# Narrow matmuls moved into units, and the first key projection by context tile, in a two-layer transformer kernel

## The chip, the cores and the metric

The kernel runs on all 8 cores of one Trainium2 chip, each core with one element of the batch and all weights. The time is that of the device for one execution, in microseconds of the slowest core. The reference and the kernel compute in float32; the kernel splits every weight and activation into a high and a low part and multiplies in three passes.

## What is computed

Two transformer blocks run one after the other on x (8, 224, 512), with a context of 750 rows of 512 and a condition vector. Each block has self-attention, cross-attention on the context and a feed-forward of 2048; 16 heads of 32. The first block rotates queries and keys (RoPE). Cut to the first block:

```python
xn = _adaln(x, noise_emb, ln1_w, ln1_b)
q, k, v = jnp.split(xn @ qkv_w.T, 3, axis=-1)
x = x + _attn(_rope(q), _rope(k), v) @ sa_out_w.T
xn = _adaln(x, noise_emb, ln2_w, ln2_b)
q = _rope(xn @ q_w.T)
k = _rope(context @ k_w.T)          # the key projection of the context
v = context @ v_w.T                 # its value projection
x = x + _attn(q, k, v) @ ca_out_w.T
xn = _adaln(x, noise_emb, ln3_w, ln3_b)
x = x + gelu(xn @ ffn_w1.T + ffn_b1) @ ffn_w2.T + ffn_b2
```

The second block has the same shape, with gates, biases and a normalised context, and ends with the last feed-forward.

## The kernel before

The six phases p = 0 to 5 are self-attention, cross-attention and feed-forward of layer 0 and of layer 1. The order of work of each engine is a string of letters in `ORDER` (line 108), one letter for a unit; `queues` (line 173) says what the letters stand for. TensorE's own order has 605 units. `BANK_TABLE` (line 138) gives each unit one of eight PSUM banks. In the TensorE program, `claim` (line 623) waits until the last user of the bank is done with it, and returns the bank.

The context arrives transposed in six tiles of 125 columns. For each, ScalarE makes the high part `ch` (line 1118) and VectorE the low part `cl` (line 916, unit cxl). A key unit (`fc`, letter F) multiplies one group of key weights (four groups) with half of the context columns, 374 or 376, in 12 matmuls (four contraction steps of three passes, lines 67 to 69, in `three_passes`). It waits for the last context tile that its half touches, then for the weights, then claims its bank. A value unit (`vc`, letter V) has 12 matmuls of 512 columns, one context tile each. The units f are projections of the block itself (12 matmuls of 224 columns), u the first matrix of a feed-forward (the same shape), dn its second.

The units z are empty: they multiply the constant `selector` with itself into a bank whose content nobody reads. Before the first scores (the flag `scored`), such a unit issues two narrow matmuls, 32 rows by 32 columns of weights on 448 columns (line 802); after it, one wide matmul, 128 by 128 on 448 (line 799). The beginning of TensorE's order is `FzzzzFzFzFzVzVzVzxVzxVzfzfzfzfzkkFz`: first key unit, four empty units, second key unit, one empty unit, and so on. There are 17 empty units before the scores. In the last feed-forward (p = 5) there are none from its first unit u on; eight stand before the transposes x of phase 5 and four behind them.

Of the kernel before, what the change touches and what calls it, by code (L numbers as in the profile page):

```python
# [25 lines left out]
NC = 750  # L26
# [68 lines left out]
def ctx_stream():  # L95
# [15 lines left out]
wwwwwwwLLwLLLLwwLLLLLLwwwwCwwwwwwwLLLLLLLLLwwwwwLwLbLwwwwwwwwwwZwwwwwwbLLLZwLLLwwwwwwwwwwwwwwwbwwwwwwwwwwwwOO  # L111
""",
    PE="""
FzzzzFzFzFzVzVzVzxVzxVzfzfzfzfzkkFzkkFmmmmVkkkkfmmtfsfftFFssskmmkkktvsvtmmmmsskskkkatmmmtmssattsssssszaayyyyzzzzzzzzzzzxzxzzzfffkkmmmmmmmzzkkmmmmmmmmf
tmmmmsmmstmmmmsssssmsmsasmsmmmkmsamtmtmmmksamssmskmmsssassmmssmsmmmmtmkmammmmtmmamsmsmsmmmssmsssmatssstsssaasssssssasXssXXaaXXXyyyyFFxxFuuuzzDuuDuDDDu
uuDDuDuDDuuDuFDuuDDDDVVxxFfffkkkkfmfkmkkmmvkttmmfmsmsvsskkkttffmkmsssmmakkstkkFmtmsmmssgtsatssassVayyyyVVxxVffkfmmkkmmkmmmmFmmmmmmmFtmmfmtmsmmsmsssmms
mmssmammssmsksmmamtkmmmmmmatmsmmssmssmmsmmsaksssssmamtmkmmmsstamsmssmmmssmmamtmsmsmsssatssasssssssasssaayyyygzzzzzzzzxxzzzzuuuuDDuuDDuuDDuuuDDDuuDuDDu
uDDDD
# [17 lines left out]
)  # L136

BANK_TABLE = """
012345671234610365041635410340457451725173651730517635713142402640246402634507260374216503721607523607572436015723604157236045213670213676074261037426
103276103270631267310267350167350136740515607345160741605461054630154623015460231546023150426135406135046135046130614723056147256456726726726372063204  # L140
562035617035276135621705316725136072130625730623157041237051237012570325736251073624103625713062574130657413067412560475102467501627345126735246173524
6173524671352647315273471523471510472315407253410753410753417503417503175624037562403724503672456721456
"""

WL_ENGINES = "VVPPPPPPPPPPPPPPVVPPPPPPPPPPPPVVVPVPPVVPPVVVVVPVVPVPVVVVPPVPPPPPPVPPPVPPPPPPPPPPPPPPPPVVVPVPPPPVPVPVPVPPPVVPPVPP"
# [27 lines left out]
def queues():  # L173
# [175 lines left out]
def program(nc, io):  # L349
    with ExitStack() as ctx:  # L350
# [271 lines left out]
        def _(pe):  # L622
            def claim(e, i=0):
                for free in bank_free(e, i):
                    pe.wait_ge(*free)
                return bank(e, i)

            pe.wait_ge(s.const, CONSTS)
            scored = False
            for e in events["PE"]:  # L630
                kind = e[0]
                if kind == "x":
# [14 lines left out]
                    mm.then_inc(s.ctx_full, 1)  # L647
                elif kind == "f":
                    _, p, g, kd = e
                    pe.wait_ge(*chunk_ready(e))  # L650
                    to = claim(e)
                    hi, lo = split_chunk(e)
                    for k in range(KT):
                        if k % 2 == 0:
# [14 lines left out]
                    mm.then_inc(s.k_full, 1)  # L669
                elif kind == "fc":  # L670
                    _, layer, g, i = e
                    pe.wait_ge(s.ctx_lo, at(("cxl", layer, 3 * i + 2)))
                    pe.wait_ge(*ctx_chunk_ready(("fc", layer, g)))
                    to = claim(e)
                    c0, c1 = KCOLS[i]
                    hi, lo = ctx_chunk(("fc", layer, g))
                    for k in range(KT):
                        c = slice(k * P, (k + 1) * P)
                        mm = three_passes(pe, to[:, 0:c1 - c0], hi[:, c], lo[:, c], ch[:, k, c0:c1], cl[:, k, c0:c1], k == 0, k == KT - 1)
                    mm.then_inc(s.fc_full, 1)  # L680
                elif kind == "vc":
                    _, layer, i = e
                    pe.wait_ge(s.ctx_lo, at(("cxl", layer, i)))
                    to = claim(e)
                    c = slice(i * CP, (i + 1) * CP)
                    for k in range(KT):
                        if i == 0:
# [61 lines left out]
                elif kind == "s":  # L749
                    _, p, g, c, j = e  # L750
                    cross = p % 3 == 1
                    kp, keys = (CP, kstc) if cross else (TP, kst)
                    scored = True
                    if c == 0 and j % 2 == 0:
                        pe.wait_ge(s.shift_free, at(("to", p, g, j // 2)))
                    to = claim(e)
# [5 lines left out]
                elif kind == "a":  # L762

                    _, p, g, c = e
                    cross = p % 3 == 1
                    tiles, kp, vals = (CT, CP, values[p // 3]) if cross else (TT, TP, vts)
                    if cross:
                        pe.wait_ge(s.vc_out, at(("vco", p // 3, 2 * c + 1)))
                    elif g == 0:
                        pe.wait_ge(s.v_out, at(("vo", p, TT - 1)))  # L770
                    pe.wait_ge(s.s_free, at(("se", p, g, c, HG - 1)))
                    to = claim(e) if c == 0 else bank(("a", p, g, 0))
                    for k in range(2):
                        kt = 2 * c + k
                        for j in range(HG):
                            h = g * HG + j
                            pe.matmul(to[HD * j:HD * (j + 1), 0:N], vals[0:kp, kt, HD * h:HD * (h + 1)], probs(p, g, c)[:, j, k, :],  # L777
                                      start=(kt == 0), stop=(kt == tiles - 1))
                        for j in range(HG):
                            mm = pe.matmul(to[HD * j:HD * (j + 1), N:2 * N], ones[0:kp, 0:HD], probs(p, g, c)[:, j, k, :],  # L780
                                           start=False, stop=(kt == tiles - 1), skip_group_check=True)
                    mm.then_inc(s.av_done, 1)
                elif kind == "u":
                    _, p, f = e
                    pe.wait_ge(*chunk_ready(e))
                    to = claim(e)
                    hi, lo = split_chunk(e)
                    for k in range(KT):
                        if k % 2 == 0:
                            pe.wait_ge(*x_ready(p, k // 2))  # L790
                        c = slice(k * P, (k + 1) * P)
                        mm = three_passes(pe, to[:, 0:N], hi[:, c], lo[:, c], xh[:, k, :], xl[:, k, :], k == 0, k == KT - 1)
                    mm.then_inc(s.u_full, 1)
                elif kind == "z":

                    pe.wait_ge(s.act_const, PICKS)
                    to = claim(e)
                    if scored:
                        pe.matmul(to[:, 0:2 * 7 * HD], selector[:, 0:P], selector[:], start=True, stop=True)
                    else:  # L800
                        for _ in range(2):
                            pe.matmul(to[0:HD, 0:2 * 7 * HD], selector[0:HD, 0:HD], selector[0:HD, :], start=True, stop=True)  # L802
                elif kind == "dn":
                    _, p, f = e
                    pe.wait_ge(s.g_lo, at(("ul", p, f)))
                    pe.wait_ge(*chunk_ready(e))
                    hi, lo = split_chunk(e)
                    for i in range(TT):
                        to = claim(e, i) if f == 0 else bank(("dn", p, 0), i)
                        c = slice(i * TP, (i + 1) * TP)  # L810
                        three_passes(pe, to[0:TP, :], hh[:, f % HS, c], hl[:, f % HS, c], hi, lo, f == 0, f == FC - 1).then_inc(s.dn_done, 1)
# [540 lines left out]
```

## Time and profile before

| | us |
|---|---|
| median of the 2 runs shown | 435.22 (432.69 to 437.75) |
| profiled execution | 433.89 |
| its span on the slowest core, core 0 | 432.0 |
| spans of the eight cores | 424.8 to 432.0 |
| TensorE busy on core 0 | 401.5 (93%) |
| VectorE, ScalarE, GpSimd busy | 326.0, 268.7, 134.3 |

The span runs from the first to the last instruction of a core; the device time of the same execution is 1.9 us longer. Busy TensorE isn't TensorE at its peak: a matmul's record begins when it starts and overlaps the next one, so the pace of a run of matmuls is read from the distance between their starts. The timeline gives the start and the time of each instruction, and merges equal neighbours (x8).

### The profile page before, as it was taken

To read this page: it belongs to the slowest core of one execution; us is meant where nothing else is said; L and a number is where in the kernel's file an instruction comes from. 1 tells how busy PE (TensorE), PEld (TensorE's weight loads), DVE (VectorE), ACT (ScalarE), POOL (GpSimd) and SP (SyncE) were. 2 spreads that over 40 slices of the span, in tenths; PEclk is the share of its full clock that TensorE was granted. 3 is DMA by queue.
4 is the path that set the end of the run, shared out by engine and by line. 5 is a ranking of instruction groups with operands and counts; after the bars stand their busy time and mean duration, and the time that the engine had idled before them with its cause. 6 is when DMAs were issued, how large, how long until landed. Compare 5 with 4: busy or idle time off the path is not lost.

```text
span 432.0 us, 9064 instructions; the slowest of 8 cores (424.8 to 432.0 us)
## 1 busy us (share of the span) xinstructions
PE 401.5 (93%) x3194; PEld 321.8 (75%) x3194; DVE 326.0 (75%) x776; ACT 268.7 (62%) x551; POOL 134.3 (31%) x135
## 2 busy tenths in 40 slices
PE   0999999999789999999889999999999999979995
PEld 0676789776656777789769788887888777768893
DVE  2476789999997999877468778897789977546463
ACT  6333477685167788647565569877287677357660
POOL 3211454014211058051324264005255100227470
PEclk9999999999996999999999999999999999999999
DMA  7938834595946740037998885550493600326641
GB/s 202 319 110 213 236 112 118 162 271 144 271 131 178 153 127 3 5 94 181 228 275 241 197 243 142 174 196 26 98 246 104 157 2 2 91 61 193 171 122 42
DMA packets 33211, 65.23 MB, mean 151 GB/s; under 512 B 4272, under 2 KB 5040, under 8 KB 33168
## 3 DMA queue, kind: packets, MB, share of 16 engines
q1 hardware_dynamic: 33168, 64.67, 54.4%
q8 instruction: 26, 0.43, 0.4%
q14 instruction: 17, 0.14, 0.2%
HBM read 56.51 MB, written 3.53 MB: 139 GB/s over the span
## 4 chain that ended last, share of the span: by engine, by line
PE 77%; DVE 10%; DMA 5%; issue 3%; ACT 2%; POOL 1%; SPq 1%; DVEq 0%; ACTq 0%
PE ps L67 16%; PE ps L69 14%; PE ps L68 14%; PE ps L759 6%; PE ps L777 6%; PE ps L780 5%; PE ps L732 5%; DMA sb_raw<-main 3%; PE ps L802 2%; DVE sb_shift L1003 2%; PE ps L667 2%; PE ps L747 2%; PE ps L736 1%; DMA sb_kstc<-sb_srck 1%; DVE sb_res L1067 1%
## 5 line engine op out<-in xcount | busy, mean ns | idle before, releaser
L1235 POOL TENSOR_TENSOR sb_w_lo_parts<-sb_raw,sb_w_hi_parts 128x512 fp32r<-128x512 f32 x76 | 99.9, 1335 | 216.1 <-ACT sb_w_hi_parts L1088 216.1
L1088 ACT ACTIVATE sb_w_hi_parts<-sb_raw 128x512 fp32r<-128x512 f32 x112 | 66.1, 627 | 22.8 <-DMA sb_raw<-main 19.6
L1179 ACT ACTIVATE sb_pt<-ps 125x448 f32<-125x448 f32 (+1 forms) x128 | 61.4, 548 | 15.3 <-PE ps L759 11.3
L67 PE MATMUL ps<-sb_xh,sb_w_hi_parts 128*128 128x224 f32 x224 | 62.3, 278 | 4.6 <-POOL sb_xl L1258 2.6
L1003 DVE TENSOR_REDUCE sb_shift<-ps 112x1 f32<-112x376 f32 x128 | 61.5, 540 | 6.6 <-PE ps L732 6.3
L69 PE MATMUL ps<-sb_xh,sb_w_lo_parts 128*128 128x224 f32 x224 | 61.4, 274 | 0.0
L68 PE MATMUL ps<-sb_xl,sb_w_hi_parts 128*128 128x224 f32 x224 | 61.3, 274 | 0.0
L67 PEld LDWEIGHTS ps<-sb_xh,sb_w_hi_parts 128*128 128x128 f32 x224 | 42.9, 191 | 8.8 <-issue 5.9
L759 PE MATMUL ps<-sb_qst,sb_kstc 99*125 99x224 f32 (+1 forms) x256 | 43.0, 288 | 0.4 <-ACT sb_pt L1179 0.4
L68 PEld LDWEIGHTS ps<-sb_xl,sb_w_hi_parts 128*128 128x128 f32 x224 | 42.9, 192 | 0.7
L827 DVE TENSOR_TENSOR sb_w_lo_parts<-sb_raw,sb_w_hi_parts 128x512 fp32r<-128x512 f32 x36 | 28.1, 790 | 20.0 <-ACT sb_w_hi_parts L1088 19.9
L69 PEld LDWEIGHTS ps<-sb_xh,sb_w_lo_parts 128*128 128x128 f32 x224 | 43.0, 192 | 0.0
L759 PEld LDWEIGHTS ps<-sb_qst,sb_kstc 99*125 99x125 f32 (+1 forms) x256 | 36.7, 192 | 5.4 <-issue 1.9
L732 PE MATMUL ps<-sb_kstc,sb_qst 96*112 96x376 f32 x128 | 37.2, 363 | 1.1 <-ACT sb_qst L1156 0.5
L780 PE MATMUL ps<-sb_pt,sb_ones 125*32 125x224 f32 (+1 forms) x512 | 37.6, 360 | 0.1
L67 PE MATMUL ps<-sb_ch,sb_cw_hi_parts 128*128 128x374 f32 (+1 forms) x64 | 23.7, 370 | 11.8 <-DVE sb_cl L916 11.8
L1171 ACT ACTIVATE sb_qst<-ps 3x448 fp32r<-3x448 f32 x32 | 16.9, 536 | 18.5 <-PE ps L747 18.1
L67 PE MATMUL ps<-sb_w_hi_parts,sb_qst 128*112 128x512 f32 x64 | 25.4, 396 | 1.8 <-DVE sb_qst L1052 1.8
L732 PEld LDWEIGHTS ps<-sb_kstc,sb_qst 96*112 96x112 f32 x128 | 20.9, 177 | 8.1 <-issue 6.0
L1035 DVE RECIPROCAL sb_rec<-ps 128x224 f32<-128x224 f32 x16 | 24.8, 1550 | 2.7 <-PE ps L780 2.7
L68 PE MATMUL ps<-sb_w_lo_parts,sb_qst 128*112 128x512 f32 x64 | 25.3, 395 | 0.0
L69 PE MATMUL ps<-sb_w_hi_parts,sb_qst 128*112 128x512 f32 x64 | 25.2, 394 | 0.0
(134 smaller groups left out, 883.6 us busy)
## 6 DMA issues: line engine op xcount, KB each, us to landing
sb_raw<-main SPq DMA_DIRECT2D x160, 256.0 KB, 4.8
sb_kstc<-sb_srck SPq DMA_DIRECT2D x48, 93.8 KB, 3.2
sb_kstc<-kflat SPq DMA_DIRECT2D x12, 375.0 KB, 7.3
sb_raw<-ctxw SPq DMA_DIRECT2D x16, 256.0 KB, 6.8
kflat<-sb_srck SPq DMA_DIRECT2D x4, 750.0 KB, 6.1
sb_ctx_raw<-ctx SPq DMA_DIRECT2D x2, 768.0 KB, 9.2
sb_ctx_raw<-ctxt SPq DMA_DIRECT2D x6, 250.0 KB, 6.7
sb_row_bias<-rows SPq DMA_DIRECT2D x4, 256.0 KB, 5.9
```

What stands on the lines that cost most here:

```text
L67: pe.matmul(out, a_hi, b_hi, start=first, stop=False)
L68: pe.matmul(out, a_hi, b_lo, start=False, stop=False)
L69: return pe.matmul(out, a_lo, b_hi, start=False, stop=last)
L732: mm = pe.matmul(to[0:TP, 0:HALF], qst[0:STACK, g % 2, j, q * TP:(q + 1) * TP], kstc[0:STACK, g % 3, j, c0:c0 + HALF], start=True, stop=True)
L759: mm = pe.matmul(to[0:kp, k * N:(k + 1) * N], keys[0:STACKM, g % (3 if cross else 2), j, kt * kp:(kt + 1) * kp], qst[0:STACKM, g % 2, j, : ...
L777: pe.matmul(to[HD * j:HD * (j + 1), 0:N], vals[0:kp, kt, HD * h:HD * (h + 1)], probs(p, g, c)[:, j, k, :], start=(kt == 0), stop=(kt == ti ...
L780: mm = pe.matmul(to[HD * j:HD * (j + 1), N:2 * N], ones[0:kp, 0:HD], probs(p, g, c)[:, j, k, :], start=False, stop=(kt == tiles - 1), skip ...
L827: dve.tensor_tensor(lo, raw(i), f32(hi), ALU.subtract).then_inc(s.w_lo_dve, 1)
L1003: dve.tensor_reduce(shift[:, u // 4, u // 2 % 2, to:to + 1], b[0:TP, 0:HALF], AX.X, ALU.max).then_inc(s.max_free, 1)
L1088: act.activation(split_chunk(c)[0], raw(i), ACT.Copy).then_inc(s.w_hi, 1)
L1179: act.activation(probs(p, g, c)[:, j, :, :], bank(("s", p, g, c, j))[0:kp, 0:2 * N].rearrange("p (a n) -> p a n", a=2), ACT.Exp, scale=SCA ...
L1235: pool.tensor_tensor(lo, raw(i), f32(hi), ALU.subtract).then_inc(s.w_lo_pool, 1)
```

## The change

- The first key unit pair, layer 0 and group 0, goes by context tile: in place of 12 matmuls on 374 (376) columns, three times 12 on 124 to 126 columns, each dozen after a wait for its own tile.
- A new function `pause` issues narrow matmuls inside a unit, in the unit's own bank, after the claim and before the waits for data. How many is said by `narrow`: two in the key units (0, 0, 1), (0, 1, 0) and (0, 1, 1), two in each of the six value units of layer 0, one in each of the projections f of phase 0 with g below 2 (four units), two in each of the first four u of phase 5, one in each of the next four.
- The empty units before the scores go from 17 to 3, all three behind the first key unit; an empty unit now always issues one wide matmul. The other units keep their order; TensorE's order has 591.
- In f, fc, vc and u the claim of the bank comes before the waits for data.
- The bank table is new. The orders of the other engines are unchanged.

```diff
+KPARTS = (((0, 0, 124), (1, 124, 250), (2, 250, 374)), ((3, 374, 500), (4, 500, 624), (5, 624, NC)))
...
-FzzzzFzFzFzVzVzVzxVzxVzfzfzfzfzkkFzkkFmmmmVkkkkfmmtfsfftFFssskmmkkktvsvtmmmmsskskkkatmmmtmssattsssssszaayyyyzzzzzzzzzzzxzxzzzfffkkmmmmmmmzzkkmmmmmmmmf
+FzzzFFFVVVxVxVffffkkFkkFmmmmVkkkkfmmtfsfftFFssskmmkkktvsvtmmmmsskskkkatmmmtmssattsssssszaayyyyzzzzzzzzzzzxzxzzzfffkkmmmmmmmzzkkmmmmmmmmftmmmmsmmstmmmm
...
+def narrow(e):
+
+    if e[:2] in (("fc", 0), ("vc", 0)):
+        return 2 if e[0] == "vc" or (e[2] < 2 and e[2:] != (0, 0)) else 0
+    if e[:2] == ("f", 0):
+        return int(e[2] < 2)
+    if e[:2] == ("u", 5):
+        return 2 if e[2] < 4 else int(e[2] < 8)
+    return 0
...
+            def pause(e, to):
+                if narrow(e):
+                    pe.wait_ge(s.act_const, PICKS)
+                for _ in range(narrow(e)):
+                    pe.matmul(to[0:HD, 0:2 * 7 * HD], selector[0:HD, 0:HD], selector[0:HD, :], start=True, stop=True)
...
                 elif kind == "fc":
                     _, layer, g, i = e
-                    pe.wait_ge(s.ctx_lo, at(("cxl", layer, 3 * i + 2)))
+                    to = claim(e)
+                    pause(e, to)
                     pe.wait_ge(*ctx_chunk_ready(("fc", layer, g)))
-                    to = claim(e)
-                    c0, c1 = KCOLS[i]
                     hi, lo = ctx_chunk(("fc", layer, g))
-                    for k in range(KT):
-                        c = slice(k * P, (k + 1) * P)
-                        mm = three_passes(pe, to[:, 0:c1 - c0], hi[:, c], lo[:, c], ch[:, k, c0:c1], cl[:, k, c0:c1], k == 0, k == KT - 1)
+                    c0 = KCOLS[i][0]
+                    for tile, c1, c2 in KPARTS[i] if (layer, g) == (0, 0) else [(3 * i + 2, *KCOLS[i])]:
+                        pe.wait_ge(s.ctx_lo, at(("cxl", layer, tile)))
+                        for k in range(KT):
+                            c = slice(k * P, (k + 1) * P)
+                            mm = three_passes(pe, to[:, c1 - c0:c2 - c0], hi[:, c], lo[:, c], ch[:, k, c1:c2], cl[:, k, c1:c2], k == 0, k == KT - 1)
                     mm.then_inc(s.fc_full, 1)
...
                 elif kind == "u":
                     _, p, f = e
+                    to = claim(e)
+                    pause(e, to)
                     pe.wait_ge(*chunk_ready(e))
-                    to = claim(e)
...
                 elif kind == "z":
 
                     pe.wait_ge(s.act_const, PICKS)
-                    to = claim(e)
-                    if scored:
-                        pe.matmul(to[:, 0:2 * 7 * HD], selector[:, 0:P], selector[:], start=True, stop=True)
-                    else:
-                        for _ in range(2):
-                            pe.matmul(to[0:HD, 0:2 * 7 * HD], selector[0:HD, 0:HD], selector[0:HD, :], start=True, stop=True)
+                    pe.matmul(claim(e)[:, 0:2 * 7 * HD], selector[:, 0:P], selector[:], start=True, stop=True)
```

## Rows read from the trace of the kernel before

**Rows 1.** The page: the chain that ended last, by engine.

```profile
PE 77%; DVE 10%; DMA 5%; issue 3%; ACT 2%; POOL 1%; SPq 1%; DVEq 0%; ACTq 0%
```

**Rows 2.** Spans and mean granted clock of three of the cores.

```profile
core 0: 432.0 us, clock 0.990
...
core 3: 431.0 us, clock 0.977
...
core 6: 424.8 us, clock 0.997
```

**Rows 3.** Timeline of TensorE, core 0: start, us, line, out<-in, shapes, count.

```profile
11.78 0.65 PE L67 MATMUL ps<-sb_ch,sb_cw_hi_parts 128*128 128x374 f32 x1 [11.78 <-DVE sb_cl L916]
...
15.34 0.51 PE L69 MATMUL ps<-sb_ch,sb_cw_lo_parts 128*128 128x374 f32 x1
15.79 3.19 PE L802 MATMUL ps<-sb_selector 32*32 32x448 f32 x8
18.91 0.68 PE L67 MATMUL ps<-sb_ch,sb_cw_hi_parts 128*128 128x376 f32 x1
...
25.81 0.33 PE L69 MATMUL ps<-sb_ch,sb_cw_lo_parts 128*128 128x374 f32 x1
```

**Rows 4.** The same timeline on core 3.

```profile
15.43 1.81 PE L802 MATMUL ps<-sb_selector 32*32 32x448 f32 x8
17.17 0.44 PE L67 MATMUL ps<-sb_ch,sb_cw_hi_parts 128*128 128x376 f32 x1
...
21.94 0.33 PE L69 MATMUL ps<-sb_ch,sb_cw_lo_parts 128*128 128x374 f32 x1
```

**Rows 5.** The same timeline on core 1, third and fourth key unit.

```profile
22.63 0.52 PE L69 MATMUL ps<-sb_ch,sb_cw_lo_parts 128*128 128x376 f32 x1
...
24.43 0.52 PE L68 MATMUL ps<-sb_cl,sb_cw_hi_parts 128*128 128x374 f32 x1
...
27.55 0.51 PE L69 MATMUL ps<-sb_ch,sb_cw_lo_parts 128*128 128x374 f32 x1
...
28.83 0.33 PE L68 MATMUL ps<-sb_cl,sb_cw_hi_parts 128*128 128x376 f32 x1
```

**Rows 6.** The same timeline, second block's transposes: core 1, then core 6.

```profile
112.45 0.41 PE L639 MATMUL ps<-sb_ident,sb_xa 112*128 112x112 f32 x2 [0.82 <-DVE sb_xa L874]
...
106.01 0.41 PE L639 MATMUL ps<-sb_ident,sb_xa 112*128 112x112 f32 x2 [0.82 <-DVE sb_xa L874]
```

**Rows 7.** A window of core 3: length, PE, PEld, DVE, ACT, POOL busy, PEclk, DMA.

```profile
93.00:96.00 3.00, 3.00 (x33) 1.72 (x26) 0.55 (x2) 0.28 (x1) 0.00 (x0) 0.50 1.02 326
```

**Rows 8.** A window of core 0, last feed-forward, the same columns.

```profile
384.00:424.00 40.00, 40.00 (x271) 35.22 (x270) 19.46 (x31) 27.75 (x57) 21.37 (x15) 1.00 0.50 145
```

**Rows 9.** Line 916 on core 0: ns min/median/max, first and last start.

```profile
L916 DVE TENSOR_TENSOR sb_cl<-sb_ctx_raw,sb_ch x6: 667/674/1755, 8.7 to 14.1; 128x500 fp32r<-128x500 f32 x6
```

**Rows 10.** Timeline of TensorE, core 0: first four units of the last feed-forward.

```profile
383.03 0.34 PE L67 MATMUL ps<-sb_xh,sb_w_hi_parts 128*128 128x224 f32 x1 [1.33 <-POOL sb_xl L1258]
...
388.35 0.27 PE L69 MATMUL ps<-sb_xh,sb_w_lo_parts 128*128 128x224 f32 x1
```

**Rows 11.** Timeline of TensorE, core 0: short matmuls, and what follows.

```profile
72.38 0.36 PE L747 MATMUL ps<-sb_ident_bf,sb_shift 112*99 112x112 bf16 x4
72.56 0.42 PE L67 MATMUL ps<-sb_ch,sb_cw_hi_parts 128*128 128x374 f32 x1
...
179.33 1.50 PE L646 MATMUL ps<-sb_ident,sb_ctx_raw 125*128 125x125 f32 x12
180.58 0.47 PE L67 MATMUL ps<-sb_w_hi_parts,sb_xh 128*112 128x512 f32 x1
```

**Rows 12.** Timeline of TensorE, core 0: a pair of narrow matmuls between projections.

```profile
48.88 0.27 PE L69 MATMUL ps<-sb_xh,sb_w_lo_parts 128*128 128x224 f32 x1
49.08 0.59 PE L802 MATMUL ps<-sb_selector 32*32 32x448 f32 x2
...
49.80 0.28 PE L68 MATMUL ps<-sb_xl,sb_w_hi_parts 128*128 128x224 f32 x1
```

More of the change, by code:

```diff
@@ L113 @@
     PE="""
-FzzzzFzFzFzVzVzVzxVzxVzfzfzfzfzkkFzkkFmmmmVkkkkfmmtfsfftFFssskmmkkktvsvtmmmmsskskkkatmmmtmssattsssssszaayyyyzzzzzzzzzzzxzxzzzfffkkmmmmmmmzzkkmmmmmmmmf
[L115 to L118, printed above, removed]
+FzzzFFFVVVxVxVffffkkFkkFmmmmVkkkkfmmtfsfftFFssskmmkkktvsvtmmmmsskskkkatmmmtmssattsssssszaayyyyzzzzzzzzzzzxzxzzzfffkkmmmmmmmzzkkmmmmmmmmftmmmmsmmstmmmm
+sssssmsmsasmsmmmkmsamtmtmmmksamssmskmmsssassmmssmsmmmmtmkmammmmtmmamsmsmsmmmssmsssmatssstsssaasssssssasXssXXaaXXXyyyyFFxxFuuuzzDuuDuDDDuuuDDuDuDDuuDuF
+DuuDDDDVVxxFfffkkkkfmfkmkkmmvkttmmfmsmsvsskkkttffmkmsssmmakkstkkFmtmsmmssgtsatssassVayyyyVVxxVffkfmmkkmmkmmmmFmmmmmmmFtmmfmtmsmmsmsssmmsmmssmammssmsks
+mmamtkmmmmmmatmsmmssmssmmsmmsaksssssmamtmkmmmsstamsmssmmmssmmamtmsmsmsssatssasssssssasssaayyyygzzzzzzzzxxzzzzuuuuDDuuDDuuDDuuuDDDuuDuDDuuDDDD
 """,
@@ L138 @@
 BANK_TABLE = """
[L139 to L142, printed above, removed]
+012345671230471234015021602376023460273620305154175415754173564217432510764321074261374262153740621374506213745610372410372742517043251704312704312473
+017230417236407236403725460674235607425074657046573406571340657413065741306451703654703645703645703470521346705216756721721721732147314567143670243612
+703671024630721603742103471623471306245013246013240162431623716042371504371620347162503476250347250167452604157264071235601723615702361570236157203617
+52306123520613520604521306542163504263504263502643502643026715432671543215643721567210567
 """
@@ L626, in claim @@
                 return bank(e, i)
+            def pause(e, to):
[3 more added lines that the diff above has]
+                    pe.matmul(to[0:HD, 0:2 * 7 * HD], selector[0:HD, 0:HD], selector[0:HD, :], start=True, stop=True)
             pe.wait_ge(s.const, CONSTS)
-            scored = False
             for e in events["PE"]:
@@ L682, in _ @@
                     _, layer, i = e
+                    to = claim(e)
+                    pause(e, to)
                     pe.wait_ge(s.ctx_lo, at(("cxl", layer, i)))
-                    to = claim(e)
                     c = slice(i * CP, (i + 1) * CP)
@@ L752, in _ @@
                     kp, keys = (CP, kstc) if cross else (TP, kst)
-                    scored = True
                     if c == 0 and j % 2 == 0:
@@ L784, in _ @@
                     _, p, f = e
+                    to = claim(e)
+                    pause(e, to)
                     pe.wait_ge(*chunk_ready(e))
-                    to = claim(e)
                     hi, lo = split_chunk(e)
@@ L796, in _ @@
                     pe.wait_ge(s.act_const, PICKS)
-                    to = claim(e)
-                    if scored:
-                        pe.matmul(to[:, 0:2 * 7 * HD], selector[:, 0:P], selector[:], start=True, stop=True)
-                    else:
-                        for _ in range(2):
-                            pe.matmul(to[0:HD, 0:2 * 7 * HD], selector[0:HD, 0:HD], selector[0:HD, :], start=True, stop=True)
+                    pe.matmul(claim(e)[:, 0:2 * 7 * HD], selector[:, 0:P], selector[:], start=True, stop=True)
                 elif kind == "dn":
```

## The prediction

> **What bounds the kernel now.** I read the page's chain first. Most of it runs along TensorE [rows 1], so a microsecond put on or taken off TensorE counts wherever nothing else waits. The spans of the cores [rows 2] say whose microseconds these are: the time is that of the slowest core, and core 6, the fastest, ends 7.2 us before core 0. All three cores shown run the same instructions. Two things part them, and the change touches one.
>
> The first is how long TensorE stays at its lower clock at the start. On core 0 the first key unit opens at 11.78 us, and its twelve wide matmuls follow each other at (15.34 - 11.78) / 11 = 0.32 us for 374 columns, which is the 1.2 GHz level (374 / 1.2 = 0.312) [rows 3]. (The granted-clock column shows 1.00 there, so in this stretch I go by spacing.) Core 3 needs (17.17 - 15.43) = 1.74 us for the eight narrow matmuls that follow, core 0 needs 3.12 us for the same eight: core 3 is already at 2.4 GHz, after one unbroken run of wide matmuls [rows 3, 4]. Four cores are like core 3 (2, 3, 5, 6). On core 0 the rise comes during the second unit pair, at about 23.4 us, and on core 1 at about 28.0, where a matmul's own time falls from 0.51 to 0.33 us and the spacing from 0.31 to 0.17; 4 and 7 are like core 1 [rows 5]. In each late core the rise waited until a whole wide unit had run without narrow matmuls around it. The delay is carried on: the transposes of the second block begin at 112.45 us on core 1 and at 106.01 on core 6 [rows 6]. So the early stage is TensorE's, and what is gained there is kept.
>
> The second is short falls of the granted clock between 90 and 135 us, around pauses of TensorE: core 3 is at 0.50 from 93 to 96 us [rows 7], and its mean is the lowest, 0.977 [rows 2], which is why it ends at 431.0 although it rose early. The change does nothing there.
>
> The last feed-forward is TensorE's too: from 384 to 424 us it is busy 40.00 of 40.00 us, at a granted clock of 1.00 [rows 8].
>
> **Early stage, by steps.** (a) The first unit can start with the first context tile and not the third. On core 0 the DVE operation that makes it begins at 8.7 us and is the long one, 1.755 us [rows 9], so it is there at 10.50. With the weight load ahead of the first matmul TensorE starts at 10.6, 1.2 us sooner than 11.78.
>
> (b) That unit and the second become 36 matmuls of 124 to 126 columns each, in place of 12 of 374 or 376, with three times the weight loads. No row has this shape, so I bound it. From above at the high clock: 48 matmuls of 224 columns with the same 128-wide weights take (388.35 - 383.03) / 47 = 0.113 us each [rows 10], and fewer columns can't take longer. From below: 125 / 2.4 = 0.052. The plain-f32 transposes of 125 columns take at most (180.58 - 179.33) / 12 = 0.104, and the bf16 ones with 99-wide weights at most (72.56 - 72.38) / 4 = 0.045 [rows 11]. I take 0.09, between these two and nearer to the one that has the same width of weights. At the low clock the floor is 125 / 1.2 = 0.104, the ceiling twice the 0.113, 0.22; I take 0.12, as the wide unit hid its loads fully there (0.312 of pure columns). So the unit costs 36 x 0.12 = 4.3 us cold or 36 x 0.09 = 3.2 warm, against 3.9 cold or 12 x 0.17 = 2.05 warm now. By tile is dearer in TensorE time; what it gives is the earlier start.
>
> TensorE: Matmul & The Clock Gate, section LDWEIGHTS, of the Trainium skill puts a weight load at its columns over 1.2 GHz, 107 ns for 128 of them; the unit would by that be 36 x 0.107 = 3.9 us at either clock, 0.7 dearer than my warm value and 0.4 cheaper than my cold one. The bf16 row speaks against it: 99 columns would be 0.083 us, and four loads and matmuls start within 0.18.
>
> (c) The four empty units behind it (eight narrow matmuls, 3.12 us cold or 1.74 warm) become three with one wide matmul each: 3 x 448 / 1.2 = 1.1 us cold.
>
> (d) Inside the units that follow, narrow ones stand before the wait for data. What a pair costs is seen between two warm units: the last matmul before it starts at 48.88, the second after it at 49.80, 0.92 us in place of 2 x 0.113, so 0.69 us [rows 12]. 448 columns alone are 0.19, so 0.31 us of a pair is the change from wide to narrow weights and back, and a single one costs 0.69 - 0.19 = 0.50. Cold a pair is (24.43 - 22.63) - 2 x 0.31 = 1.18 [rows 5]. I take the switch as paid by each group, whatever its size.
>
> TensorEngine Tiling (Array Packing), section Key Properties, of the Trainium skill says that going from one tiling mode to another drains TensorE. That speaks against splitting narrow matmuls into more groups: without it ten of them would cost 10 x 0.19 = 1.9 us. The pair's 0.31 us beyond its columns agrees with it.
>
> Counted from the code, the early narrow ones fall from 34 to 22: two in each of three key units and six value units, one in each of four projections of the block. (The change's own words count 24 and 44.) From the fourth key unit on there were 12 pairs, 12 x 0.69 = 8.3 us, and there are 7 pairs and 4 single ones, 7 x 0.69 + 4 x 0.50 = 6.8: 1.5 us less on every core.
>
> Now the clock. The unbroken wide run at the start grows from 3.9 us to 4.3 + 1.1 = 5.4 us, and starts sooner. Four of eight cores rose in or right behind the shorter run; I take it that the longer one does for most, the slowest included. Then core 0: 10.6 + 4.3 + 1.1 = 16.0, a pair 16.7, the second unit 19.9, a pair and the third unit (0.7 + 2.05) 22.7 us, where it now ends at 25.81 + 0.17 = 25.98 [rows 3]: 3.3 saved. Core 1, whose first tile is 0.1 us later: 22.8 for 27.55 + 0.31 = 27.86 [rows 5], 5.1 saved. Core 3, whose first tile is 0.25 us sooner: 22.4 for 21.94 + 0.17 = 22.1 [rows 4], 0.3 lost. With (d)'s 1.5: core 0 gains 4.8, core 1 6.6, core 3 1.2.
>
> The reordered waits (bank first, then data) cost nothing: each bank that is claimed was last held by a unit several units back, and the tables of the other engines don't change. If a bank were late, the unit behind it would wait too, and DVE with it.
>
> **Last feed-forward.** Its first four units get a pair each, the next four one each: 12. The pair of the first lies in the 1.33 us in which TensorE waits for the activations now [rows 10], so it costs nothing; without that cover it is 0.69. The others have no cover (40.00 of 40.00 busy, the 47 steps without a hole): 3 x 0.69 + 4 x 0.50 = 4.1 us, paid in full at the end, as the closing DVE steps follow the last matmul. Lower bound, columns alone: 10 x 0.19 = 1.9.
>
> **Sum.** Core 0: 432.0 - 4.8 + 4.1 = 431.3. Core 1: 429.9 - 6.6 + 4.1 = 427.4. Core 3: 431.0 - 1.2 + 4.1 = 433.9, now the slowest: 1.9 us more span than 432.0. The profiled execution took 433.89 us with a span of 432.0, so 435.8. It was 1.3 us below the median of the runs, 435.22; from there it would be 437.1. I say 436.5, 0.3% over the median.
>
> **Rivals.**
> 1. *The clock stays low beyond the key units.* If the short matmuls step at 0.22 cold, and runs of them don't bring the clock up, core 0 goes 10.6 + 7.9 + 1.1 + 1.2 + 7.9 = 28.7, the third unit ends at 28.7 + 1.2 + 3.7 = 33.6 and not 25.98, and the fourth adds 2.2 over its warm time: 9.8 lost, 1.5 regained, 4.1 paid, so 432.0 + 12.4 = 444.4 and a time of 446, slower. It decides from about 0.2 us per short matmul, with the rise later than 30 us. For it: narrow matmuls kept the clock down on four cores. Against it: a wide run of 3.9 us was enough on the others. 5 in 100.
> 2. *Short matmuls are dear, but the clock rises.* 0.22 cold in the first unit (+3.6) and 0.113 warm in the second (+0.8): core 3 at 438.3, time 440. The loads are three times as many, and no row shows their shape cold. 15 in 100.
> 3. *The narrow ones of the last feed-forward cost their columns or less.* At 1.9 us for 4.1, core 3 ends at 431.7, time 434; if they cost nothing, 429.8 and 432. For it: wide and narrow switches may be cheaper where weights wait ready. Against it: the pair measured in [rows 12] stands between units of the same kind. 20 in 100.
> 4. *The slowest core is a late riser without many falls of the clock.* Then its 4.8 to 6.6 us come through: a time near 431. The falls come in different places on each core, so another execution may deal them otherwise. 10 in 100.
> 5. *The forecast*, 435 to 438: 50 in 100.
>
> The range takes in rivals 2 to 4: 431 to 441. A measurement of this kernel tells 2% (8.7 us) from no change, so faster means below 426.5 and slower above 443.9: 3 and 5 in 100; within, 92.
>
> **What would show it.** First matmul at 10.6 us on core 0, 36 short ones per unit at about 0.12 us; spacing at the high-clock level by about 16 us on at least six cores; the second block's transposes on the late cores some 5 us sooner; a pair in the last feed-forward at 0.69 and a single at 0.50, and the stretch from its first unit to its last matmul 4 us longer. The prediction fails if the rise comes after the second unit on most cores, or if the last feed-forward doesn't lengthen.

## The result and the profile after

| | us |
|---|---|
| changed kernel, median of 11 runs | 446.65 (443.77 to 449.02) |
| kernel before, median of 10 runs | 432.34 (430.31 to 437.75) |
| ratio, with its 95% interval | 1.034 (1.030 to 1.038) |
| profiled execution of the changed kernel | 443.77, span 442.0 |

The change costs 3.4%, 14.3 us between the medians. Here and below a median is of all runs, while a ratio leaves out the few runs in which one die ran at a visibly lower clock. The two profiled executions show only 9.9 us of the loss, as the one of before lies 1.55 us above its median and the one of after 2.9 below. The means of the eight spans are 428.7 and 439.8.

The page of the changed kernel: its span, the busy times, and the chain that ended last (beside [rows 1]).

```profile
span 442.0 us, 9172 instructions; the slowest of 8 cores (434.6 to 442.0 us)
...
PE 415.0 (94%) x3245; PEld 334.2 (76%) x3245; DVE 325.6 (74%) x776; ACT 269.8 (61%) x551; POOL 133.9 (30%) x135
...
PE 75%; DVE 11%; DMA 5%; ACT 3%; issue 3%; POOL 1%; SPq 0%; DVEq 0%; ACTq 0%
```

Spans and mean granted clock of the cores of [rows 2], and of the new slowest:

```profile
core 0: 438.2 us, clock 0.992
...
core 3: 441.4 us, clock 0.990
...
core 6: 434.6 us, clock 1.000
core 7: 442.0 us, clock 0.992
```

The other engines have the same busy times as before, within 1.1 us; TensorE alone grew, by 13.5 us on the slowest core. Core 3 has fewer falls of the clock in this execution (its mean is 0.990, and was 0.977). Even so its span is 10 us longer than before.

Timeline of TensorE on core 7, the start (start, us, line, out<-in, shapes, count), beside [rows 3 to 5]:

```profile
10.96 0.44 PE L68 MATMUL ps<-sb_ch,sb_cw_hi_parts 128*128 128x124 f32 x1 [10.96 <-DVE sb_cl L931]
11.20 0.42 PE L69 MATMUL ps<-sb_cl,sb_cw_hi_parts 128*128 128x124 f32 x1
11.41 0.42 PE L70 MATMUL ps<-sb_ch,sb_cw_lo_parts 128*128 128x124 f32 x1
...
15.69 0.41 PE L69 MATMUL ps<-sb_cl,sb_cw_hi_parts 128*128 128x126 f32 x1
15.90 0.41 PE L70 MATMUL ps<-sb_ch,sb_cw_lo_parts 128*128 128x126 f32 x1
...
18.45 0.42 PE L70 MATMUL ps<-sb_ch,sb_cw_lo_parts 128*128 128x124 f32 x1
18.67 1.43 PE L817 MATMUL ps<-sb_selector 128*128 128x448 f32 x3
20.03 0.95 PE L643 MATMUL ps<-sb_selector 32*32 32x448 f32 x2
20.91 0.47 PE L68 MATMUL ps<-sb_ch,sb_cw_hi_parts 128*128 128x126 f32 x1
...
28.44 0.41 PE L70 MATMUL ps<-sb_ch,sb_cw_lo_parts 128*128 128x126 f32 x1
28.78 0.95 PE L643 MATMUL ps<-sb_selector 32*32 32x448 f32 x2
29.66 0.68 PE L68 MATMUL ps<-sb_ch,sb_cw_hi_parts 128*128 128x374 f32 x1
...
38.20 0.52 PE L70 MATMUL ps<-sb_ch,sb_cw_lo_parts 128*128 128x376 f32 x1
38.64 0.67 PE L643 MATMUL ps<-sb_selector 32*32 32x448 f32 x2
```

The first unit's 36 matmuls take (18.45 - 10.96) + 0.21 = 7.7 us, and each is 0.213 us behind the last, whether it has 124 or 126 columns. The second unit takes the same again (20.91 to 28.44). The matmuls of 374 columns behind it are still at 0.31 us, the 1.2 GHz level, and so are the 376 ones up to 38.20. The first sign of 2.4 GHz on this core is the pair at 38.64 (0.67 us for 0.95). The other cores rise between 31.6 us and there, core 0 at the end of its third key unit, whose last matmul is this:

```profile
31.86 0.34 PE L70 MATMUL ps<-sb_ch,sb_cw_lo_parts 128*128 128x374 f32 x1
```

The second block's transposes, core 1 and core 6, beside [rows 6]: 6.1 and 7.6 us later.

```profile
118.59 0.41 PE L655 MATMUL ps<-sb_ident,sb_xa 112*128 112x112 f32 x2 [0.81 <-DVE sb_xa L889]
...
113.61 0.41 PE L655 MATMUL ps<-sb_ident,sb_xa 112*128 112x112 f32 x2 [0.81 <-DVE sb_xa L889]
```

The last feed-forward on core 7, beside [rows 10, 12]:

```profile
387.51 0.59 PE L643 MATMUL ps<-sb_selector 32*32 32x448 f32 x2
388.91 0.34 PE L68 MATMUL ps<-sb_xh,sb_w_hi_parts 128*128 128x224 f32 x1 [0.81 <-POOL sb_xl L1273]
...
390.21 0.27 PE L70 MATMUL ps<-sb_xh,sb_w_lo_parts 128*128 128x224 f32 x1
390.41 0.59 PE L643 MATMUL ps<-sb_selector 32*32 32x448 f32 x2
390.93 0.37 PE L68 MATMUL ps<-sb_xh,sb_w_hi_parts 128*128 128x224 f32 x1
391.13 0.27 PE L69 MATMUL ps<-sb_xl,sb_w_hi_parts 128*128 128x224 f32 x1
...
399.01 0.40 PE L70 MATMUL ps<-sb_w_hi_parts,sb_qst 128*112 128x512 f32 x1
399.33 0.38 PE L643 MATMUL ps<-sb_selector 32*32 32x448 f32 x1
399.65 0.37 PE L68 MATMUL ps<-sb_xh,sb_w_hi_parts 128*128 128x224 f32 x1
399.86 0.28 PE L69 MATMUL ps<-sb_xl,sb_w_hi_parts 128*128 128x224 f32 x1
```

The first pair lies ahead of a wait that is still there (0.81 us). A later pair costs (391.13 - 390.21) - 0.223 = 0.70 us. A single one costs (399.86 - 399.01) - 0.233 - 0.111 = 0.51; the 0.233 is the usual distance behind a matmul of 512 columns, as the one at 399.01.

One table follows the work through all kernels of this study. Each figure is the mean over eight cores of a profiled execution, read from the timelines: the start of the first key unit, of the first value unit (the first with 512 columns), of the second block's transposes, of the transposes ahead of the last feed-forward, and of the last matmul.

| kernel | key | value | 2nd block | last ff | last matmul | last ff to last matmul |
|---|---|---|---|---|---|---|
| before | 11.7 | 28.2 | 109.4 | 375.5 | 423.3 | 47.8 |
| after | 10.2 | 36.4 | 116.0 | 382.9 | 434.5 | 51.6 |
| after_again | 10.5 | 37.0 | 116.1 | 383.0 | 434.6 | 51.6 |
| e1_halves | 11.6 | 25.2 | 104.5 | 370.1 | 421.7 | 51.6 |
| e1_again | 11.6 | 25.5 | 104.7 | 369.7 | 421.3 | 51.6 |
| e2_tiles_alone | 10.3 | 38.3 | 119.2 | 385.3 | 434.4 | 49.1 |
| e3_ff_clean | 10.4 | 36.5 | 115.8 | 381.5 | 430.5 | 49.0 |
| e4_no_narrow | 10.5 | 33.1 | 109.2 | 374.8 | 424.0 | 49.2 |
| e5_tiles_layer1 | 11.6 | 26.7 | 107.6 | 376.6 | 424.0 | 47.4 |
| e6_halves_no_narrow | 11.6 | 22.8 | 99.1 | 363.5 | 411.0 | 47.4 |
| e7_two_parts | 10.9 | 28.2 | 107.3 | 373.8 | 425.4 | 51.6 |
| e8_wide_first | 11.5 | 21.1 | 97.0 | 363.4 | 410.8 | 47.4 |
| e9_halves_ff_clean | 11.5 | 24.9 | 104.2 | 369.4 | 418.3 | 48.9 |
| e10_twice | 10.4 | 28.6 | 108.0 | 374.6 | 426.2 | 51.6 |

From before to after: TensorE starts 1.5 us sooner, is 8.2 us late at the first value unit, 6.6 at the second block, 7.4 at the last feed-forward and 11.2 at the end. So some 7.4 us come from ahead of the last feed-forward, 6.6 of them from ahead of the second block, and 3.8 from the last feed-forward. There six cores of the kernel before took 47.4 us, and cores 3 and 5 took 49.0 and 49.1: their granted clock falls to 0.50 for 3.4 us, on core 3 from 380.5 to 383.9 us. (The prediction had read such falls between 90 and 135 us alone.)

The start of the kernel before also differs from one execution to the next. e5 has the same instructions up to 185 us; in its profile only two cores rise late, at 23.0 and 27.5 us, for four in the profile of before, and it is 1.5 us ahead at the first value unit and 1.8 at the second block. Differences of that size between two rows of the table can be chance.

### The profile page after: what moved, and what is told of

It is laid out like the page before. It is cut to its first block, busy times and chain, and to the rows that moved or that the text cites. A ratio compares the mean times of both kernels' runs of the same rounds, so it can differ in the third digit from the quotient of the medians.

```text
span 442.0 us, 9172 instructions; the slowest of 8 cores (434.6 to 442.0 us)
## 1 busy us (share of the span) xinstructions
PE 415.0 (94%) x3245; PEld 334.2 (76%) x3245; DVE 325.6 (74%) x776; ACT 269.8 (61%) x551; POOL 133.9 (30%) x135
## 4 chain that ended last, share of the span: by engine, by line
PE 75%; DVE 11%; DMA 5%; ACT 3%; issue 3%; POOL 1%; SPq 0%; DVEq 0%; ACTq 0%
PE ps L68 16%; PE ps L70 15%; PE ps L69 15%; PE ps L778 6%; PE ps L796 6%; PE ps L752 5%; PE ps L799 5%; DMA sb_raw<-main 3%; PE ps L643 2%; DVE sb_shift L1018 2%; PE ps L684 2%; PE ps L767 1%; DMA sb_ctx_raw<-ctxt 1%; DVE sb_res L1082 1%; PE ps L756 1%
## 5 line engine op out<-in xcount | busy, mean ns | idle before, releaser
L842 DVE TENSOR_TENSOR sb_w_lo_parts<-sb_raw,sb_w_hi_parts 128x512 fp32r<-128x512 f32 x36 | 28.2, 796 | 20.2 <-ACT sb_w_hi_parts L1103 20.2
L68 PE MATMUL ps<-sb_ch,sb_cw_hi_parts 128*128 128x374 f32 (+3 forms) x80 | 31.1, 389 | 11.2 <-DVE sb_cl L931 11.0
L70 PE MATMUL ps<-sb_ch,sb_cw_lo_parts 128*128 128x374 f32 (+3 forms) x80 | 30.2, 377 | 0.0
L69 PE MATMUL ps<-sb_cl,sb_cw_hi_parts 128*128 128x374 f32 (+3 forms) x80 | 30.2, 377 | 0.0
L68 PEld LDWEIGHTS ps<-sb_ch,sb_cw_hi_parts 128*128 128x128 f32 x80 | 19.5, 244 | 13.7 <-issue 13.0
```

The lines of the kernel that those rows point to most:

```text
L68: pe.matmul(out, a_hi, b_hi, start=first, stop=False)
L69: pe.matmul(out, a_hi, b_lo, start=False, stop=False)
L70: return pe.matmul(out, a_lo, b_hi, start=False, stop=last)
L842: dve.tensor_tensor(lo, raw(i), f32(hi), ALU.subtract).then_inc(s.w_lo_dve, 1)
```

## The experiments

Three things had to be told apart: the length of the short matmuls, the clock that stays low, and the narrow matmuls. A ratio below is to the kernel before, run beside on the same chip. The kernels e1 to e4 ran on one chip, after_again, e5, e6 and e8 on a second, e7, e9, e10 and e1_again on a third.

**The changed kernel once more** (after_again), beside the experiments.

> The changed kernel itself, on the chip of the next three runs, so that they can be set against it there. Theory: 1.03 to 1.035 of the kernel before, as in its own measurement. Rival (chips differ in how much the low clock at the start costs): 1.02 or less.

446.65 us, 1.032 (1.024 to 1.040): the loss repeats, with the same marks in the table to within 0.6 us. The two cores that kept 1.2 GHz through the fourth key unit (6 and 7, to 38.7 and 38.8 us) are the longest of its profile (443.1 and 445.9 us), as core 7, the last to rise, is in the profile of the changed kernel.

**By halves again, all else as changed** (e1_halves, e1_again).

```diff
-for tile, c1, c2 in KPARTS[i] if (layer, g) == (0, 0) else [(3 * i + 2, *KCOLS[i])]:
+for tile, c1, c2 in [(3 * i + 2, *KCOLS[i])]:
```

> The changed kernel with its first key units in halves again (12 matmuls of 374 or 376 columns); everything else as changed. Theory: by-tile units cost the time, because 36 short matmuls step at 0.213 us at the low clock (7.7 us a unit against 3.75) and a run of them does not bring the clock up. Then the first unit starts at about 11.8 us, the clock is up on most cores by 16 to 24 us, the third key unit ends some 6 to 9 us sooner than in the changed kernel, and the time is 434 to 437 us, ratio to the kernel before 1.005 (the 4.1 us of the last feed-forward stay, the early narrow ones give 2 to 3 back). Rival: the narrow matmuls inside the units do it; then the clock still rises after 30 us and the time stays above 442.

> The halves with all other parts of the change, once more, as the partner of the next run on its chip and because the kernel before had short falls of the granted clock to 0.81 on the first chip. 0.99 to 1.0 of the kernel before.

432.01 us, 0.989 (0.985 to 0.993) on one chip; 432.57, 0.999 (0.997 to 1.002) on the other. The first is below the 434 to 437 us expected. The kernel took the same time on both chips; it was the one before that took 436.34 beside the first and 433.07 beside the second. On the first chip the least mean clock of a core is 0.967 to 0.982 in the eleven runs of the kernel before that its ratio uses, and 0.980 to 0.989 in the four of e1_halves, so the kernel before loses there to a lower clock (the last section has more on it). The loss of the change is gone, with the new bank table and the earlier claims still in place, so it hangs on the loop by tile and not on those. TensorE on core 0:

```profile
11.53 0.65 PE L68 MATMUL ps<-sb_ch,sb_cw_hi_parts 128*128 128x374 f32 x1 [11.53 <-DVE sb_cl L931]
...
14.16 0.42 PE L70 MATMUL ps<-sb_ch,sb_cw_lo_parts 128*128 128x374 f32 x1
14.41 0.34 PE L68 MATMUL ps<-sb_ch,sb_cw_hi_parts 128*128 128x374 f32 x1
...
14.93 0.78 PE L817 MATMUL ps<-sb_selector 128*128 128x448 f32 x3
15.64 0.60 PE L643 MATMUL ps<-sb_selector 32*32 32x448 f32 x2
```

After the first wide unit, with three wide empty ones behind it, all eight cores are at 2.4 GHz by 14 to 18 us in both runs. In the profile of the kernel before, four cores rose in that stretch and four at 23 to 28 us, behind eight narrow matmuls. The second block starts 4.9 us sooner than in that profile and 3.1 sooner than in that of e5; the last feed-forward gives 4.2 of it back (51.6 us for 47.4).

**The loop by tile alone, in the kernel before** (e2_tiles_alone): no `pause`, all 17 empty units as before.

```diff
-pe.wait_ge(s.ctx_lo, at(("cxl", layer, 3 * i + 2)))
...
-for k in range(KT):
+for tile, c1, c2 in KPARTS[i] if (layer, g) == (0, 0) else [(3 * i + 2, *KCOLS[i])]:
+    pe.wait_ge(s.ctx_lo, at(("cxl", layer, tile)))
+    for k in range(KT):
```

> The kernel before with only the first key unit pair by context tile; its 44 to 34 early narrow matmuls and empty units as they were. Theory (tiles): two units at 7.7 instead of 3.75 us, less 1.2 us of earlier start, and the third unit cold on every core: 9 to 11 us more, 441 to 443 us, ratio 1.02 to 1.026. Rival (the narrow ones inside the units do it): no more than 2 us over before, ratio at most 1.005.

444.77 us, 1.018 (1.014 to 1.022), where 441 to 443 was expected. This one part costs 10.1 us at the first value unit, more than the whole change, as the narrow empty units are still there too.

**No narrow matmuls in the last feed-forward** (e3_ff_clean): `narrow` returns 0 for every u.

> The changed kernel without the twelve narrow matmuls of the last feed-forward. Theory: they are paid in full, 3 pairs at 0.69 and 4 single at 0.50, so 4.1 us less than the changed kernel, 442.5 us, ratio to before 1.024. Rival (they change the clock or the order of arrivals): 1 us or less, or more than 6.

441.93 us, 1.012 (1.006 to 1.018), the early marks as in the changed kernel. The stretch to the last matmul shrinks from 51.6 to 49.0 us and not to 47.4. A lower clock takes up the rest. Windows of core 0, columns as in [rows 7]:

```profile
384.00:396.00 12.00, 10.67 (x80) 9.63 (x79) 6.79 (x13) 9.32 (x19) 3.16 (x4) 1.00 0.36 101
396.00:408.00 12.00, 12.00 (x70) 10.59 (x70) 4.31 (x8) 6.68 (x14) 7.82 (x6) 0.82 0.65 197
```

All eight cores show 0.82 to 0.88 from 396 to 408 us. Cores 0 to 3 are at 0.81 for 15.1 us, and their stretches are 49.5 to 49.6 us; cores 4 to 7 are at 0.81 for 7.4 us, and theirs are 48.5.

**By tile, without any narrow matmul** (e4_no_narrow): `narrow` returns 0.

> The changed kernel without any narrow matmul, by tile as changed. If short matmuls with full weight loads do not bring the clock up, TensorE stays at the low clock through both by-tile units (0.213 us per matmul, about 17 us in one run with three wide ones in it) and rises only in the third or fourth key unit: 13 us less than the changed kernel, 433 to 434 us. If the narrow pair between the two units held the clock down, it rises within them, the second unit runs at 0.107 us, and the time is 427 to 430 us.

434.44 us, 0.997 (0.994 to 1.000). Core 0 runs from the first key unit for some 21 us with nothing narrow and no pause between (the three wide empty units are still there):

```profile
26.59 0.41 PE L69 MATMUL ps<-sb_cl,sb_cw_hi_parts 128*128 128x126 f32 x1
26.81 0.41 PE L70 MATMUL ps<-sb_ch,sb_cw_lo_parts 128*128 128x126 f32 x1
27.02 0.62 PE L68 MATMUL ps<-sb_ch,sb_cw_hi_parts 128*128 128x374 f32 x1
...
32.12 0.42 PE L69 MATMUL ps<-sb_cl,sb_cw_hi_parts 128*128 128x376 f32 x1
32.38 0.34 PE L70 MATMUL ps<-sb_ch,sb_cw_lo_parts 128*128 128x376 f32 x1
```

The short ones keep 0.213 us to the end of both units, and the clock rises at 32.12, in the second of the wide units behind them. On all eight cores it rises between 29.0 and 32.3. So the narrow pairs were not what held it through the two units.

**By tile where the clock is already high** (e5_tiles_layer1): the loop of e2 with `(layer, g) == (1, 0)`, at 185 us.

> The kernel before, with the by-tile split moved to the first key unit pair of layer 1, where TensorE is at its high clock. If a 128-wide weight load sets the pace (256 cycles, 0.107 us at 2.4 GHz), 72 short matmuls take 7.7 us where 24 wide ones took 4.1: 3.6 us more, ratio 1.005 to 1.01, and the granted clock stays at 1.00 there. Rival: 7.7 us of short matmuls let the clock fall in that stretch as they keep it from rising at the start; then the units behind run at half pace for some microseconds, the granted clock shows it on several cores, and the cost is 6 us or more.

434.54 us, 1.007 (1.002 to 1.011). TensorE, core 0:

```profile
185.32 0.28 PE L69 MATMUL ps<-sb_cl,sb_cw_hi_parts 128*128 128x124 f32 x1
185.44 0.28 PE L70 MATMUL ps<-sb_ch,sb_cw_lo_parts 128*128 128x124 f32 x1
...
193.14 0.28 PE L70 MATMUL ps<-sb_ch,sb_cw_lo_parts 128*128 128x126 f32 x1
```

From the second to the last of the 72 matmuls they stand (193.14 - 185.32) / 70 = 0.112 us apart, about half of the step at 1.2 GHz. That pair of units takes 8.0 us for 24 x 0.171 = 4.1, and the stretch from the second block to the last feed-forward is 2.9 us longer than before. The granted clock stays at 1.00 through it.

**By halves, without any narrow matmul** (e6_halves_no_narrow): e1 and e4 together.

> The changed kernel with the first key units in halves and without any narrow matmul (the three empty units with one wide matmul stay). If TensorE alone sets both stages: against the halves with narrow ones (0.989 of before) 4.1 us less at the end and 9 pairs and 4 single ones less early, 8.2 us, so about 12 us: ratio 0.96 to 0.965. Rival: VectorE's rotation of the keys or the weights become the bound early on, and only the 4.1 us and a part of the rest come through: 0.97 to 0.98.

421.42 us, 0.977 (0.975 to 0.979): the fastest kernel here, 2.3% ahead of the one before. It was expected at 0.96 to 0.965; against e1 the last matmul comes 10.7 us sooner (421.7 and 411.0), for the 12 expected.

**Two parts of 250 and 124 or 126 columns** (e7_two_parts).

```diff
-KPARTS = (((0, 0, 124), (1, 124, 250), (2, 250, 374)), ((3, 374, 500), (4, 500, 624), (5, 624, NC)))
+KPARTS = (((1, 0, 250), (2, 250, 374)), ((4, 374, 624), (5, 624, NC)))
```

> The changed kernel with the first key units in two parts (250 and 124 or 126 columns) in place of three. If the load sets the pace, both widths step at 0.213 us, a unit takes 24 x 0.213 = 5.1 us cold against 7.7; it starts with the second tile, at 11.1 us. The third key unit ends some 5 us sooner than in the changed kernel if the clock stays low through both, more if it rises; ratio 1.01 to 1.02. If the matmul itself set the pace, the 250 columns would take longer than the 124.

437.61 us, 1.010 (1.005 to 1.016). TensorE, core 0:

```profile
10.71 0.41 PE L69 MATMUL ps<-sb_cl,sb_cw_hi_parts 128*128 128x250 f32 x1
...
12.84 0.41 PE L70 MATMUL ps<-sb_ch,sb_cw_lo_parts 128*128 128x250 f32 x1
...
15.29 0.42 PE L70 MATMUL ps<-sb_ch,sb_cw_lo_parts 128*128 128x124 f32 x1
```

The matmuls of 250 columns stand (12.84 - 10.71) / 10 = 0.213 us apart at 1.2 GHz, as the 124 ones behind them do. Four cores (2, 3, 4, 6) rise at 13 to 15 us, in the first unit's short part behind the 250 columns, core 5 inside the second unit, the rest at 23 us or later, core 0 last, at about 33.

**Wide empty units ahead of the first key unit** (e8_wide_first): e6 with 22 wide empty units before the first key unit, while TensorE waits for the context, and none behind it.

> As the run without narrow matmuls and with halves, but with 22 empty units of one wide matmul each ahead of the first key unit, while TensorE waits for the first context tiles, and none behind it. If wide matmuls on any data bring the clock up, every core starts the first key unit at the high clock: it takes 2.05 us for 3.75, the 1.1 us of the three wide ones behind it go, and no core rises late; 3 to 5 us less than without them, ratio 0.95 to 0.957. Rival: the clock falls again before the data come, or the real work starts cold; no difference from the run without them.

422.94 us, 0.979 (0.975 to 0.984); 0.95 to 0.957 was expected, and it is no faster than e6. All cores open the first key unit at the high clock; on core 5 it falls again from 13.3 to 16.7 us. The second block starts 2.1 us sooner than in e6, and by the last feed-forward the lead is 0.2 us. Where it went isn't settled; two cores show falls of the clock between 210 and 217 us that e6 doesn't have.

**By halves, narrow ones early but none in the last feed-forward** (e9_halves_ff_clean): e1 and e3 together.

> The halves with the early narrow matmuls, and none in the last feed-forward. Theory: 4.1 us less than with them, so 0.01 lower in the ratio to the kernel before, where the granted clock stays at 1.00 from the first feed-forward unit on. Rival: without them the granted clock falls there to 0.81, as in the changed kernel without them; each 10 us at 0.81 cost 2.3, and only 2 us or less are gained.

430.77 us, 0.994 (0.989 to 0.999), 1.8 us below e1_again. In the profile six cores are at the 47.4 us of before; cores 4 and 5 took 53. Core 4, a window and two matmuls of its timeline:

```profile
384.00:424.00 40.00, 40.00 (x220) 34.74 (x219) 15.73 (x26) 20.63 (x43) 18.11 (x14) 0.81 0.43 114
```

```profile
383.40 0.30 PE L70 MATMUL ps<-sb_xh,sb_w_lo_parts 128*128 128x224 f32 x1
...
385.80 0.30 PE L70 MATMUL ps<-sb_xh,sb_w_lo_parts 128*128 128x224 f32 x1
```

The 18 steps between take 2.40 us, 0.133 each, where the clock of 1.00 gives 0.111. On this core some 42 us at 0.81 up to the last matmul cost 5.8 us, 1.4 for each 10 us where 2.3 was expected. The ten runs fall in two groups. In five of them, the profiled one among them, two or more cores have a mean clock of 0.977 or less, and the times are 430.3 to 432.0 us. In four others no core is below 0.985, and they are 426.5 to 428.8 us, 3.8 to 6.1 below e1_again, for the 4.1 of the theory. (The tenth, 431.86 us, has its lowest core at 0.984.)

**Each short matmul streams its columns twice** (e10_twice): output, high and low operand get a further dimension of two, with step zero on the inputs, so that the w columns of a tile are read twice; the second copy goes to an unused part of the bank. That is more work with the same 36 weight loads in a unit. Cut:

```diff
+out = bass.AP(tensor=out.tensor, offset=out.offset, ap=[out.ap[0], [378 - (c1 - c0), 2], [1, w]])
+bh, bl = (bass.AP(tensor=x.tensor, offset=x.offset, ap=[x.ap[0], [0, 2], [1, w]]) for x in (bh, bl))
```

> The changed kernel, but each short matmul of the first two key units streams its tile's columns twice, the copy into an unused part of the bank: the same 72 matmuls and weight loads with 248 to 252 columns each. If the weight load sets the pace, they still step at 0.213 us at the low clock although they stream twice the columns. If the clock goes by the columns that flow, it now rises in the first unit, by about 15 us, on all cores, the rest steps at 0.107, and the time is 435 to 438 us, ratio 1.005 to 1.015, so the same by-tile order costs hardly half. If it is the many weight loads that keep the clock down, the pace is the same, the rise stays after 30 us and the ratio at 1.03.

435.20 us, 1.005 (1.001 to 1.008): twice the columns, and 11 us faster than the change. TensorE, core 0:

```profile
11.57 0.41 PE L68 MATMUL ps<-sb_ch,sb_cw_hi_parts 128*128 128x248 f32 x1
11.79 0.41 PE L69 MATMUL ps<-sb_cl,sb_cw_hi_parts 128*128 128x248 f32 x1
...
13.92 0.42 PE L70 MATMUL ps<-sb_ch,sb_cw_lo_parts 128*128 128x252 f32 x1
14.13 0.34 PE L68 MATMUL ps<-sb_ch,sb_cw_hi_parts 128*128 128x252 f32 x1
14.31 0.28 PE L69 MATMUL ps<-sb_cl,sb_cw_hi_parts 128*128 128x252 f32 x1
```

Twice the columns at the same step of 0.213 us: up to 252 columns the step is not that of the columns but of what each matmul brings whatever its width, its weight load above all. (No run changed the load alone. That it is not the bare instruction is seen in [rows 11]: a bf16 matmul and its load of 99 columns step at 0.045 us at the high clock.) And the clock rises at 14.1 us, inside the first unit; on all eight cores between 13 and 17. The same instructions with one copy do not bring it up in either unit, on any core of the five profiles by tile (after, after_again, e2, e3, e4).

## Why the prediction was wrong

It said 436.5 (431 to 441), 92 in 100 for within 2%; it came out 446.65, slower. Rival 1 is what happened: 7.9 us for a unit (7.7 measured), the rise later than 30 us, a time of 446. It had been given 5 in 100. That its time meets the median is in part luck: on core 0, for which it was worked out, the clock rose at 31.8 us, the third unit ended at 32.0 us for the rival's 33.6, and the span was 438.2 for 444.4; cores 7, 3 and 1 were longer.

- **Right: the first tile.** TensorE starts 1.5 us sooner in the mean (1.2 forecast), and at 9.6 us on core 0 (10.6 forecast).
- **Right: the narrow ones inside units.** Beyond the first value unit the delay shrinks from 8.2 us to 6.9 at the first selection of k and 6.6 at the second block; 1.5 was forecast for 12 pairs becoming 7 pairs and 4 singles.
- **Right: the last feed-forward.** 47.4 us on an undisturbed core became 51.6 on all eight, 4.2 for 4.1; the first pair hidden, a pair 0.70 (0.69 forecast), a single 0.51 (0.50). TensorEngine Tiling (Array Packing), section Key Properties, of the Trainium skill says that a change of tiling mode drains TensorE; the trace agrees, with 0.32 us of a single one beyond its 0.19 of columns.
- **Wrong: "I take 0.12, as the wide unit hid its loads fully there".** Measured 0.213. The wide row had 0.312 us of columns for each load, so it could hide any load up to 0.312; it bounds the load from above and says nothing of its length. At 1.2 GHz the step is 0.213 us for 124, 126, 248, 250 and 252 columns alike (after, e7, e10). At 2.4 GHz it is 0.111 to 0.112 for 124 and 126 columns (e5) and for the 224 of the last feed-forward (before), and 0.117 to 0.119 for 248 to 252 (e7, e10). So at the high clock the ceiling 0.113 was the value itself: 224 columns alone are 0.093, so those matmuls were paced by something other than their columns already, and 0.09 was too low.
- **Wrong: "I take it that the longer one does for most".** The longer unbroken run was one of short matmuls. In the changed kernel, after_again, e2, e3 and e4 no core rose within it, in e4 not in 16 us without narrow ones; in e10 all rose within 3 to 7 us of their first matmul. This was the dearer step, as it also left the second unit, the pairs and the third unit at the low clock. The reading behind it, that the rise waited for a wide unit "without narrow matmuls around it", doesn't hold either: on core 1 the third key unit has a pair on both sides [rows 5], and the clock rose in the pair behind it. What the eight cores have in common is that each rose during or just behind a wide unit, and the change took two wide units away.

Core 0's sum forecast the end of the third key unit at 22.7 us, and it came at 31.86 + 0.17 = 32.0, 9.3 us later. The terms: the start came 1.0 us sooner; the first unit took 7.7 us for 4.3, +3.4; the second 7.7 for 3.2, +4.5; the two pairs cost 1.18 each at the low clock for 0.69, +1.0; the third unit took 3.55 for 2.05, +1.5. That makes 9.4. The step of the short matmuls has 3.4 of it and, by 36 x 0.111 = 4.0 in the second unit, 0.8 more, together 4.2. The clock has the other 3.7 of the second unit, 1.0 and 1.5, together 6.2.

TensorE: Matmul & The Clock Gate, section LDWEIGHTS, of the Trainium skill puts 128 columns at 107 ns. At 2.4 GHz the measured step of 0.111 us is close to that; at 1.2 GHz the step is 0.213, twice the rule, and the measurement decides: at that clock a unit is 7.7 us and not 3.9.

Rival 3 is ruled out by 47.4 and 51.6. Rival 2 had the costs right and the clock wrong; e10 is nearest to it (28.6 us at the first value unit, before 28.2). By an estimate from these rows, even a high clock from the start would not have made the loop by tile pay: 36 x 0.111 = 4.0 us for 2.05, twice, is 3.9 us dearer, against 1.2 to 1.5 us of earlier start.

The part that does pay was mixed in. Fewer narrow matmuls at the start, with three wide ones behind the first unit, are worth 3.1 to 4.9 us at the second block (e1 against e5 and before; the two were not told apart). The narrow ones of the last feed-forward cost 4.2 of it. Without any the kernel is at 421.4.

## What to carry to other kernels

Before a matmul is cut along its columns, count its weight loads. Here no piece stepped faster than 0.213 us at 1.2 GHz, and a load that lies hidden under a wide matmul shows only that it is shorter than that matmul. Don't take a full busy share as a sign that the clock will rise: a row of short matmuls with a load each looks busy in the record and left the clock at 1.2 GHz for both units, where the same instructions with twice the columns brought it up in 3 to 7 us. When a change bundles edits with opposite signs, measure each alone: here one of them was worth 3 to 5 us and was buried.

## What the runs showed of the hardware

The shortest step of matmuls with 128 x 128 weights in these passes follows the granted clock (0.213 us at 1.2 GHz and 0.111 us at 2.4), and the busy time of TensorE shows nothing of it: at 1.2 GHz a matmul's record of 0.42 us overlaps the next one at 124 and at 248 columns.

The 0.81 level in the last feed-forward was not expected. In the profiles it appears where there are no narrow matmuls, on two of the three chips of the experiments: e2, e3 and e4 on one, e9 on another (cores 4 and 5 from about 381 us to the end, +5.8 and +5.7 us), while in the profiles of e5, e6 and e8 on the third no core lost time there (all at 47.4 us). With the narrow ones (after, after_again, e1_halves, e1_again, e7, e10), all 48 core profiles have 51.6 us and no 0.81. e4, which has no early ones either, shows 0.81 early too, on all eight cores from about 42 us on, for 4.4 to 15.1 us; e6, without them on the third chip, doesn't. Two profiles have short stretches of it elsewhere (e3 at 234 us and e4 at 186 us, 3.8 to 5.0 us on two cores each). So on some chips these matmuls buy back a part of the 4.2 us that they cost: removing them gained 1.8 us (e9 against e1_again), and in e3 the stretch shortened by 2.6 us. TensorE: Matmul & The Clock Gate, section "Seeing it yourself", of the Trainium skill describes a peak-current limiter that takes a whole die to 13/16 once three of its cores run dense matmuls, and holds it while the load lasts. The 0.81 agrees in size, and in e3 all cores of both dies show it; but it ends after 7.4 or 15.1 us there, with the matmuls still running, and in e9 only two cores of the second die show it. What decides when it sets in was not tried.
